# A scan layer with routed experts on eight cores: the first step's operations reordered, weight casts in shorter runs

### What does this kernel compute?

```python
xn = layernorm(x)                                   # x: (8, 4096, 1024)
xz = einsum('bld,ed->ble', xn, in_proj_w)           # 1024 -> 2048, then split in x and z
x, z = silu(dwconv4(x)), silu(dwconv4(z))
dtr, Bm, Cm = split(x_proj_w @ x)                   # 64, 16, 16
delta = softplus(dt_proj_w @ dtr + dt_proj_b)
h_t = exp(delta_t * A) * h_{t-1} + delta_t * x_t * B_t      # 16 states for each of 1024 channels
y_t = sum_n(h_t * C_t) + D * x_t
s = concat(y, z) @ out_proj_w.T
g = silu(top-2-of-8 experts(xn) + shared expert(xn))        # each 1024 -> 512 -> gelu -> 1024
out = x_in + s * g
```

### What was edited?

Four programs are reordered around step 0 (vector, scalar, tensor and sync), with the same operations as before. VectorE runs the scans, the routing and the product with C of step 0 between the tail copies of chunk 0, and closes step 0 with the start of step 1 before the loop, which now begins at step 1. ScalarE and TensorE follow that order. SyncE issues the z stores one by one between other transfers, and the window of chunk 1 and its first weights ahead of the weight stores 2 and 3. The casts on GpSimd walk the weights by columns: expert weights in runs of 1024 elements (2 KB of bf16) with the rows inside, the output weights with `k` outside.

```diff
@@ sync
+            sp_z(sp, 0, 4)
+            sp_z(sp, 0, 5)
+            sp_window(sp, 1)
+            sp_z(sp, 0, 6)
+            sp_wic(sp, 1, 0)
+            sp_z(sp, 0, 7)
             sp_wic_store(sp, 2)
             sp_wic_store(sp, 3)
-            for j in range(4, 8):
-                sp_z(sp, 0, j)
-            sp_wic(sp, 1, 0)
-            sp_window(sp, 1)
@@ tensor
         def pe_filler_a(pe, s):
-            if batch_at(s) is not None:
+            if s >= 1 and batch_at(s) is not None:
                 pe_ranks(pe, batch_at(s))
@@
             pe_dt(pe, 0)
+            pe_ip(pe, 0, 4)
             pe_dt(pe, 1)
             for i in (3, 4):
                 for t in (2 * i, 2 * i + 1):
                     pe_R(pe, t)
                 for t in (2 * i, 2 * i + 1):
                     pe_gate(pe, t)
-                pe_ip(pe, 0, i + 1)
+            pe_ip(pe, 0, 5)
@@
                 if s >= 1:
                     pe_idents(pe, s - 1)
+                else:
+                    pe_ranks(pe, 0)
@@ scalar
             for i in pairs_of(s):
-                act_rs(act, i)
+                if s >= 1:
+                    act_rs(act, i)
@@
             act_exps(act, 0, 0)
+            act_ipe(act, 0, 4)
             act_softplus(act, 1)
             act_xt(act, 3)
-            act_ipe(act, 0, 4)
             act_exps(act, 0, 1)
             act_xt(act, 4)
+            act_gexp(act, 0)
+            act_exps(act, 0, 2)
             act_ipe(act, 0, 5)
-            act_gexp(act, 0)
             act_cve(act, 0, 4)
-            act_exps(act, 0, 2)
             act_ipe(act, 0, 6)
+            act_exps(act, 0, 3)
             act_cve(act, 0, 5)
-            act_exps(act, 0, 3)
+            act_rs(act, 5)
             act_ipe(act, 0, 7)
             act_cve(act, 0, 6)
+            act_exps(act, 1, 0)
             act_cve(act, 0, 7)
+            act_exps(act, 1, 1)
@@
-                if s + 1 < NS:
+                if 1 <= s < NS - 1:
                     act_exps(act, s + 1, 0)
                 act_filler_a(act, s)
-                if s + 1 < NS:
+                if 1 <= s < NS - 1:
                     act_exps(act, s + 1, 1)
@@ vector
             dve_scan(dve, 0, 0)
-            for s in range(NS):
-                if s >= 1:
+            dve_tail(dve, 0, 4)
+            dve_scan(dve, 0, 1)
+            dve_tail(dve, 0, 5)
+            dve_scan(dve, 0, 2)
+            dve_gap0(dve, 0)
+            dve_tail(dve, 0, 6)
+            dve_scan(dve, 0, 3)
+            dve_hc(dve, 0)
+            dve_tail(dve, 0, 7)
+            dve_route_b(dve, 0)
+            dve_dbx(dve, 1)
+            dve_scan(dve, 1, 0)
+            dve_head(dve, 1, 0)
+            dve_norm(dve, 10)
+            dve_norm(dve, 11)
+            dve_tail(dve, 1, 0)
+            dve_close(dve, 2)
+            for s in range(1, NS):
+                if s >= 2:
                     dve_scan(dve, s, 0)
-                else:
-                    for j in range(4, 8):
-                        dve_tail(dve, 0, j)
@@ gpsimd, casts
                 gp.dma_start(out=ap[nm + "_d"][e * 128:(e + 1) * 128, 0:4096].rearrange(
-                                 "r (a b) -> r a b", b=2048),
+                                 "r (a b) -> a r b", b=1024),
                              in_=ap["w_" + nm][e * 128:(e + 1) * 128, :].rearrange(
-                                 "r (a b) -> r a b", b=2048)).then_inc(*up16("cw_" + nm, e))
+                                 "r (a b) -> a r b", b=1024)).then_inc(*up16("cw_" + nm, e))
@@
-                gp.dma_start(out=ap["wo_d"][:, h * 4:(h + 1) * 4, :],
-                             in_=ap["w_out"][:, h * 4:(h + 1) * 4, :]).then_inc(*up16("cwo", h))
+                gp.dma_start(out=ap["wo_d"][:, h * 4:(h + 1) * 4, :].rearrange("p k d -> k p d"),
+                             in_=ap["w_out"][:, h * 4:(h + 1) * 4, :].rearrange("p k d -> k p d")
+                             ).then_inc(*up16("cwo", h))
```

### Where does the old version spend its time?

One profiled execution on the slowest core, in us unless ns is written; L12 is line 12 of the kernel. 1 busy time (PEld: TensorE's weight loads), 2 busy tenths in 40 slices (PEclk: granted clock), 3 DMA queues, 4 the chain that ended last, 5 costly groups with the idle time before them and its releaser, 6 DMA issues.

```text
span 2309.9 us, 26879 instructions; the slowest of 8 cores (2292.1 to 2309.9 us)
## 1 busy us (share of the span) xinstructions
PE 1554.2 (67%) x8005; PEld 762.6 (33%) x8005; DVE 1970.2 (85%) x1287; ACT 1560.4 (68%) x2332; POOL 977.2 (42%) x357
## 2 busy tenths in 40 slices
PE   5543454342785787878788778786677787767856
PEld 3311122121442444444444444443222233223222
DVE  5477999995796897989889898999769888999896
ACT  3543454442994888888988999888466666666652
POOL 1044417550002043667747866781433232325431
PEclk9765656676897998988999989998787987879778
DMA  9748346879459232664335433641567545556543
GB/s 201 238 135 108 128 116 201 213 128 141 110 137 235 87 125 86 156 231 123 119 122 197 126 112 97 187 124 51 181 185 200 142 119 126 160 158 159 130 103 91
DMA packets 200495, 334.22 MB, mean 145 GB/s; under 512 B 100824, under 2 KB 127960, under 8 KB 193954
## 3 DMA queue, kind: packets, MB, share of 16 engines
q1 hardware_dynamic: 147282, 186.08, 26.6%
q0 software_dynamic: 36960, 117.35, 24.6%
q10 hardware_dynamic: 16112, 29.07, 3.4%
HBM read 329.88 MB, written 114.12 MB: 192 GB/s over the span
## 4 chain that ended last, share of the span: by engine, by line
DVE 26%; PE 25%; issue 21%; ACT 18%; DMA 4%; SPq 2%; another core or an unknown queue 2%; POOL 1%; ACTq 1%; DVEq 1%; POOLq 0%
PE P L366 24%; DVE W L1602 14%; ACT dA L1152 7%; DVE W L1629 5%; ACT L1152 2%; DVE W L1646 1%; DMA yzt<-yz_d 1%; ACT yo L1176 1%; SPq L403 1%; DVE delta L1609 1%; DMA Bb<-bc_d 1%; ACT xzh L1083 1%; ACT xc L1109 1%; DVE bst L1341 1%
## 5 line engine op out<-in xcount | busy, mean ns | idle before, releaser
L1602 DVE TENSOR_TENSOR_SCAN W<-dA,W 128x2055 bf16<-128x2055 f32 x256 | 1132.2, 4432 | 20.8 <-DVE W L1629 15.1
L1152 ACT ACTIVATE dA<-delta,aneg 128x512 f32<-128x512 f32 x1024 | 653.7, 711 | 150.5 <-DVE W L1602 143.4
L366 PE MATMUL P<-W,idb 128*128 128x512 bf16 x1024 | 276.0, 430 | 118.1 <-DVE W L1646 118.1
L1646 DVE TENSOR_TENSOR W<-W,Cb 128x8192 bf16<-128x8192 bf16 x64 | 283.2, 4425 | 7.8 <-DVE hcar L1639 2.0
L1873 POOL DMA_INDIRECT xg<-xs_d,ixx x78 | 280.7, 3599 | 21.0 <-issue 20.5
L1629 DVE TENSOR_TENSOR W<-u,Bb 128x8192 bf16<-128x8192 bf16 x64 | 282.7, 4417 | 1.1 <-DMA Bb<-bc_d 1.0
L1866 POOL DMA_INDIRECT xs_d<-xn,ixs x64 | 192.2, 3003 | 182.7 <-DVE base L1452 166.8
L1873 POOL DMA_INDIRECT y<-y_d,ixy x64 | 212.6, 3322 | 104.4 <-PE P L366 84.6
L366 PE MATMUL P<-wo,yzt 128*128 128x512 bf16 x960 | 237.5, 410 | 6.4 <-ACT yzt L1222 6.4
L366 PE MATMUL P<-xw,wic 128*128 128x512 bf16 (+1 forms) x960 | 215.0, 378 | 13.8 <-DMA xw<-xnt_d 12.8
L366 PE MATMUL P<-w2a,hT 128*128 128x512 bf16 x560 | 150.8, 418 | 83.9 <-ACT yo L1176 68.4
(11 more groups left out here) (182 smaller groups left out, 2143.5 us busy)
## 6 DMA issues: line engine op xcount, KB each, us to landing
wic<-wic_d SPq DMA_DIRECT2D x112, 384.0 KB
y_d<-yo ACTq DMA_DIRECT2D x55, 512.0 KB
xf<-x SPq DMA_DIRECT2D x32, 512.0 KB, 7.7
Bb<-bc_d SPq DMA_DIRECT2D x8, 2048.0 KB
Cb<-bc_d SPq DMA_DIRECT2D x8, 2048.0 KB
w_d<-w_w POOLq DMA_DIRECT2D x16, 1024.0 KB, 24.1
yzt<-yz_d SPq DMA_DIRECT2D x28, 512.0 KB
xo<-x POOLq DMA_DIRECT2D x28, 512.0 KB
```

The costliest lines, as they stand in the source:

```text
L366: return pe.matmul(out, lhsT, rhs, start=first, stop=last, skip_group_check=True)
L1152: op = act.activation(apv(sb["dA"], ((k % 3) * 4 + m) * WS + 1, [[1, T]]), sb["delta"][:, (s % 2) * T:(s % 2 + 1) * T], AF.Exp, scale=sb[" ...
L1602: dve.tensor_tensor_scan(w, apv(sb["dA"], (k % 3) * 4 * WS, [[1, 4 * WS - 1]]), w, 0.0, ALU.mult, ALU.add).then_inc(*up("sc", k))
L1646: dve.tensor_tensor(w, w, apv(sb["Cb"], 0, [[T, NST], [1, T]]), ALU.mult).then_inc(*up("hc", s))
```

### How long did it take before?

| what | value |
|---|---|
| median of 3 runs | 2319.91 us (2319.77 to 2331.26) |
| the profiled execution's own time | 2311.44 us |
| its span on the slowest core (core 3) | 2309.9 us (cores: 2292.1 to 2309.9) |
| busy: VectorE, TensorE, ScalarE, GpSimd | 1970.2, 1554.2, 1560.4, 977.2 us |
| share of the span | 85%, 67%, 68%, 42% |
| chain that ended last, by engine | VectorE 26%, TensorE 25%, issue 21%, ScalarE 18%, DMA 4% |
| granted TensorE clock, mean of the cores | 0.825 to 0.832 |

### What did the forecast say?

The prediction took engines waiting behind one another's program order, none saturated, as the bound where the change acts. It summed 2319.9 - 30 (idle removed) + 5 (contention), casts zero, to 2295 us, range 2275 to 2314.

### Faster or slower?

Slower: a run takes 3.7% more time than it did.

The changed kernel takes 2426.73 us, the median of 4 runs (2392.39 to 2436.59; a fifth, not counted in it, took 2455.55), against 2320.05 us (2319.77 to 2331.26). The ratio is 1.0369, 95% interval 1.024 to 1.0499: slower by 3.7%, where a gain of 25 us was forecast. In most runs of the changed kernel some cores, mostly those of one die, were granted a lower clock and took longer, which widens the interval: the run whose cores all kept the clock took 2392.39 us, and in three others the four cores of the other die took at most 2385.6 us.

A forecast was written before the change was run, and what follows sets the result against it.

The forecast's parts named there:

- the order of operations, and not any engine's capacity, held back the start: Step 0: nothing saturated, engines wait on program order; some 5 of VectorE's 35.0 us idle stay, step 1's second scan near 130 us.
- 5 us lost to contention: First ten tiles: scatters start earlier and meet the moved stores and weight loads, taking about 5 us off the gain.
- ScalarE's stall of 18.18 us in step 2: ScalarE stands 18.18 us in step 2 with no releaser shown; claimed to move with the scatters and stay about as long.
- move the same bytes in shorter runs: Weight casts: same bytes, shorter runs, needed much later than their 24.1 us landing; counted zero, a few microseconds either way.
- The strongest way to the other side: Shorter cast runs and earlier scatters fill DMA engines while weight loads are due, adding three or four stalls; near 2335 us.

### Why was the prediction wrong?

The main cause of the 3.7% is the new shape of the weight casts. Their outermost dimension has 4 entries, and such a cast ran on about 4 of the 16 DMA engines: with nothing beside it, it moved 47 GB/s at 29% of the engines and took 23.8 us to land, where one by rows took 11.6 us. GpSimd sent the next only when the last was nearly done, so the 16 expert casts ended at 841 us instead of 720, and TensorE stood for 92.10 us before the first expert block. The two output weight casts, 4 outermost entries too, took 53.7 us to land against 17.0 by rows, and held up gathers of expert weights behind them. All changed casts, put alone into the kernel before, cost 95 us (2423.86 us, ratio 1.041, 1.0372 to 1.0447). With 2 outermost entries for the expert casts the kernel took 2683.32 us and a cast alone moved 25 GB/s; with 16 entries, runs four times shorter and the output casts as before, it took 2263.99 us.

The Trainium skill has the rule (DMA: Bandwidth & Descriptors, "Why a DMA increments its semaphore by 16 and not by 1"): descriptor generation looks at the slowest dimension that is not 1 on the source and on the destination side, and takes the largest number of engines up to 16 that divides both. By that rule 4 entries give 4 engines, 2 give 2, and 16 or 128 give 16. These runs agree: casts nearly alone held 29.0%, 14.9%, 79.8% and 84.9% of the 16 engines.

Step by step:

- That the order of operations, and not any engine's capacity, held back the start: right. The forecast said that 30 of 35 us of idle VectorE would go and the second scan of step 1 start near 130 us instead of 160.10; it started at 126.16.
- That most of this reaches the end, with 5 us lost to contention: right. The reordering alone measured 2289.04 us against 2315.36, ratio 0.9879 (0.9849 to 0.9908), that is 28 us (26 by the medians) where 25 were forecast.
- That ScalarE's stall of 18.18 us in step 2 moves with the scatters and stays about as long: right only in part. ScalarE's longest wait from 126 to 240 us was 8.61 us. VectorE waited 17.52 us, now in step 1, where it had waited 11.73 us in step 2. That the scatters cause this stall was not tested.
- That the casts "move the same bytes in shorter runs" and count zero, because they are needed much later: this step failed, and it is the main error, 0 forecast against 95 us measured. It weighed bytes and run length and did not look at what the new walk put outermost. "Needed much later" was true, but not by enough. With the reordering alone the first gather starts at 694.82 us and TensorE needs it at 798.16 us, a slack of 103 us. The changed casts put that gather at 841.03 us, 146 us later. And nothing was put down for the gathers that stand behind the output casts, whose wait could not be hidden.
- The strongest way to the other side named the casts and 2335 us, but by full DMA engines that delay weight loads. It was the reverse: DMA engines some 70% idle, and GpSimd held up behind each cast. Its sum does not come out either: three or four stalls of 18.18 us on top of 2295 us are 2350 to 2368 us.

How the parts add up: the reordering gives 28 us back and the casts take 95. The changed kernel should then be at 2320 + 95 - 28 = 2387 us, and its fastest run took 2392.39.

Of the 95, the two output weight casts are some 50: with expert casts by rows, and those two still with `k` outermost, the ratio was 1.0096 (1.0056 to 1.0136), against 0.9879 without them. No operation needed their data then; but GpSimd's gathers of expert weights stand behind them, and TensorE waited 32.72 and 23.27 us for two of these, 56 us together. In the changed kernel the same two waits are 31.11 and 25.45 us. The expert casts make up the other 45 or so, which is less than the 92.10 us wait. TensorE came to its first expert block at 847.81 us, 50 us later than with the reordering alone (798.16). The rest of the wait is time that TensorE had gained: with row casts it waits 37.24 us near 570 us of the kernel before for a load of the shared expert's input, and in the changed kernel there is no such wait. This split is argued from times and rows; no kernel had the expert casts changed and the output casts as before with 4 entries.

What stays open: the changed kernel's median of 2426.73 us stands 40 us above that sum. In the profiled run the two slowest cores, 6 and 7, had a granted TensorE clock of 0.72 and 0.73 from 1600 to 2000 us, cores 3 to 5 had 0.83 to 0.85. What lowered it is not known and no experiment was made on it. Open is also why 16 engines did not give four times the rate of 4: 74 GB/s with short runs and 115 GB/s by rows, against 47.

### What carries over to other kernels?

When a transfer's access pattern is rewritten, read its outermost dimension before its run length: here 4 entries in place of 128 left some 70% of the DMA engines' time unused while a cast ran, and the changed casts cost 95 us. Put a number on the slack of a transfer that is "needed much later": the time at which its consumer comes to it, less the time at which it lands, against what the change can add for each transfer times their number. Look also at who is queued behind it on the same issuing engine: a cast that nobody waited for held up a gather that TensorE waited for. In this kernel, short runs with 16 outermost entries took away a wait of 40 us that other loads had behind long background copies.

### What did the runs show of the hardware that was not expected?

- A copy between two DRAM tensors issued by GpSimd, with casting, ran at 47 GB/s with 4 outermost entries and at 25 GB/s with 2, with nothing else moving; by rows (128 entries) it ran at 115 GB/s, nearly alone.
- The median time to landing did not show the loss (24.1 us before, 27.3 after); the spacing of issues did: mostly pairs within 1 us before, single casts 24 us apart or more after.
- GpSimd issued casts one at a time, and waited out most of each, wherever a cast was some 2060 packets, with 2, 4 and 16 outermost entries alike; casts of some 140 packets went out in pairs.
- Shorter runs were not what hurt: with 512-byte runs and 16 outermost entries the kernel came to 0.9744 of its time, 25 us less than contiguous rows with the same order of step 0 (2263.99 against 2289.04 us), although a cast nearly alone took longer (17.1 against 11.6 us to landing). TensorE's waits over 19 us sum to 45.90 us instead of 87.51, mainly since the wait of 40.47 us for another load is gone.
